# Mixing weights loaded from Pool's queue; inverse stage unrolled, with one mode load per image and terms made in pieces

### Which function is being tuned?

```python
x_ft = jnp.fft.rfft2(x)
top = jnp.einsum('bixy,ioxy->boxy', x_ft[:, :, :m1, :m2], w1)      # m1 = m2 = 32, complex, 64 x 64 channels
bot = jnp.einsum('bixy,ioxy->boxy', x_ft[:, :, -m1:, :m2], w2)
out_ft = zeros; out_ft[:, :, :m1, :m2] = top; out_ft[:, :, -m1:, :m2] = bot
return jnp.fft.irfft2(out_ft, s=(h, w))
...
x = x + _L1_conv_ref(_gn(x), ...)
```

### Which lines change?

The weights of the mixing stage, real and imaginary, are issued from Pool's queue with their own semaphores; SyncE's queue keeps the modes, ScalarE's queue the stores. In the inverse stage all loops are unrolled. An image's mixed modes are loaded once, into one of two buffers, in one DMA of 128 partitions (the first image's from ScalarE's queue, the others from SyncE's queue, asked for between the loads of the groups). The copy with swapped halves is not loaded any more; VectorE makes the imaginary terms across the halves with factor 1 or -1 in four pieces, ScalarE the others in four pieces, between the pairs of the image before. SyncE waits for the store of a buffer itself; Pool issues stores without waiting for earlier ones.

```diff
+            p_loaded = [sem(f"mode_weights{i}") for i in range(2)]
...
+            PIECES = 4
+            PC = C // PIECES
+            SAME_AT = {8 + 2 * k: k for k in range(PIECES)}
+            CROSS_AT = {8: (0, 0), 11: (0, 1), 14: (1, 0), 17: (1, 1)}
...
                 @block.sync
                 def _(sp):
                     for s in range(2):
-                        with sp.Fori(0, NCH // 2) as i:
+                        for cw in range(NCH):
+                            j = cw % 2
+                            sp.wait_ge(mixed, 2 * (s * NCH + cw) + 2)
+                            pos = cw * MC if s == 0 else KX * M2 - MC - cw * MC
+                            sp.dma_start(XM[j][:, :, :], xm[:, :, pos:pos + MC]).then_inc(w_loaded[j], 16)
+                        if s == 0:
+                            for n in ("irow", "icol"):
+                                sp.dma_start(*T[n]).then_inc(tab, 16)
+                    def x_load(t):
+                        c, c0 = B - 1 - t // NG, group_at(t % NG)
+                        for a in (1, 0):
+                            sp.dma_start(XW[t % NX][:, a, :, :].rearrange("p c w -> p (c w)"),
+                                         x1_rows[a * P:(a + 1) * P, c // 2, c % 2, c0 * W:(c0 + CG) * W]
+                                         ).then_inc(loaded[t % NX], 16)
+                    def y_load(i):
+                        if i >= 2:
+                            sp.wait_ge(same_done, PIECES * (i - 1))
+                            sp.wait_ge(cross_done, 4 * (i - 1))
+                        if i == 1:
                             for j in range(2):
-                                sp.wait_ge(mixed, (i * 2 + j) * 2 + 2 * NCH * s + 2)
-                                cw = i * 2 + j
-                                sp.dma_start(WT[j][0:P:2, :, :],
-                                             views[s][0][:, :, bass.ds(cw * MC, MC)]).then_inc(w_loaded[j], 16)
-                                pos = cw * MC if s == 0 else cw * (-MC) + (KX * M2 - MC)
-                                sp.dma_start(XM[j][:, :, :], xm[:, :, bass.ds(pos, MC)]).then_inc(w_loaded[j], 16)
-                        if s == 0:
-                            for n in ("irow", "icol", "sign"):
-                                sp.dma_start(*T[n]).then_inc(tab, 16)
-                    def x_load(i, j, g):
-                        c0 = group_at(g)
-                        for a in (1, 0):
-                            sp.dma_start(XW[g % NX][:, a, :, :].rearrange("p c w -> p (c w)"),
-                                         x1_rows[a * P:(a + 1) * P, bass.ds(i * -1 + (NQ - 1), 1), 1 - j,
-                                                 c0 * W:(c0 + CG) * W].rearrange("p b k -> p (b k)")
-                                         ).then_inc(loaded[g % NX], 16)
-                    for g in range(KEPT):
-                        sp.sem_inc(loaded[g], 32)
+                                sp.wait_ge(y_stored[j], 2 * NCH * 64 + 16)
+                        c = B - 1 - i
+                        sp.dma_start(YA[i % 2][:, :, :], yd[2 * c:2 * c + 2, :, :, :].rearrange("q k m c -> (q k) m c")
+                                     ).then_inc(y_loaded[i % 2], 16)
                     sp.wait_ge(mixed, 2 * 2 * NCH + 2)
-                    for g in range(KEPT, IN_W0):
-                        x_load(0, 0, g)
-                    for j in range(2):
-                        sp.wait_ge(y_stored[j], 2 * NCH * 64 + 16)
-                    def body(i, first):
-                        for j in range(2):
-                            sp.wait_ge(y_ready, i * 2 + j + 1)
-                            for n, dst in enumerate((YA, YB)):
-                                for half in range(2):
-                                    q = half if n == 0 else 1 - half
-                                    sp.dma_start(dst[half * C:(half + 1) * C, :, :],
-                                                 yd[bass.ds(batch(i, j) * 2 + q, 1), :, :, :]
-                                                 .rearrange("q k m c -> (q k) m c")).then_inc(y_loaded, 16)
-                            for g in range(NG):
-                                G0 = j * NG + g
-                                if first and G0 < IN_W0:
-                                    continue
-                                sp.wait_ge(x_free, i * (2 * NG) + G0 + 1)
-                                x_load(i, j, g)
-                    body(0, True)
-                    with sp.Fori(1, B // 2) as i:
-                        body(i, False)
+                    for t in range(KEPT, IN_W0):
+                        x_load(t)
+                    sp.wait_ge(mixed, 4 * NCH + 4)
+                    for t in range(IN_W0, B * NG):
+                        if t >= NX:
+                            sp.wait_ge(stored[t % NX], t // NX * 32)
+                        x_load(t)
+                        if t == IN_W0 or t % NG == 3 and 0 < t // NG < B - 1:
+                            y_load(t // NG + 1)
...
-                                pe.wait_ge(w_loaded[j], i * 48 + NCH // 2 * 48 * s + 48)
+                                pe.wait_ge(w_loaded[j], i * 16 + NCH // 2 * 16 * s + 16)
+                                pe.wait_ge(p_loaded[j], i * 32 + NCH // 2 * 32 * s + 32)
...
-                    pe.sem_inc(row_done, 2 * NR)
-                    pe.sem_inc(col_done, 2)
-                    pe.wait_ge(tab, 48)
-                    with pe.Fori(0, B // 2) as i:
-                        def rows(n):
-                            j, o = n // NR, group_at(n % NR // 4) + n % 4 * 2
-                            if n % NR == 0:
-                                pe.wait_ge(y_ready, i * 2 + j + 2)
-                            pe.wait_ge(row_out, i * (2 * NR) + n + 1)
-                            nc.tensor.matmul(bank(6 + n % 2, W),
-                                             YY[j][:, o:o + 2, :, :].rearrange("p o r k -> p (o r k)"),
-                                             irow, start=True, stop=True).then_inc(row_done, 1)
-                        def cols(n):
-                            pe.wait_ge(row_out, i * (2 * NR) + 2 + n + 1)
-                            pe.wait_ge(added, i * (2 * NR) + n + 1)
-                            for a in range(2):
-                                last = nc.tensor.matmul(bank(n % 2 * 2 + a), TS[n % 2][:, a * P:(a + 1) * P], icol,
-                                                        start=True, stop=True)
-                            last.then_inc(col_done, 1)
-                        rows(0)
-                        for n in range(2 * NR):
-                            if n + 1 < 2 * NR:
-                                rows(n + 1)
-                            cols(n)
+                    pe.wait_ge(tab, 32)
+                    def rows(n):
+                        i, o = n // NR, group_at(n % NR // 4) + n % 4 * 2
+                        if n % NR == 0:
+                            pe.wait_ge(same_done, PIECES * (i + 1))
+                            pe.wait_ge(cross_done, 4 * (i + 1))
+                        if n >= 2:
+                            pe.wait_ge(row_out, n - 1)
+                        nc.tensor.matmul(bank(6 + n % 2, W),
+                                         YY[i % 2][:, o:o + 2, :, :].rearrange("p o r k -> p (o r k)"),
+                                         irow, start=True, stop=True).then_inc(row_done, 1)
+                    def cols(n):
+                        pe.wait_ge(row_out, n + 1)
+                        if n >= 2:
+                            pe.wait_ge(added, n - 1)
+                        for a in range(2):
+                            last = nc.tensor.matmul(bank(n % 2 * 2 + a), TS[n % 2][:, a * P:(a + 1) * P], icol,
+                                                    start=True, stop=True)
+                        last.then_inc(col_done, 1)
+                    rows(0)
+                    for n in range(B * NR):
+                        if n + 1 < B * NR:
+                            rows(n + 1)
+                        cols(n)
...
-                    def imag(s, cw, j):
-                        act.dma_start(WT[j][1:P:2, :, :], views[s][1][:, :, bass.ds(cw * MC, MC)]
-                                      ).then_inc(w_loaded[j], 16)
-                    imag(0, 0, 0)
-                    imag(0, 1, 1)
...
-                                if h == 1:
-                                    if not final:
-                                        imag(s, i * 2 + j + 2, j)
-                                    elif s == 0:
-                                        imag(1, j, j)
...
-                    act.wait_ge(tab, 48)
-                    with act.Fori(0, B // 2) as i:
-                        for j in range(2):
-                            act.wait_ge(y_mean, i * 2 + j + 1)
-                            act.wait_ge(row_done, i * (2 * NR) + j * NR + NR)
```

(120 more changed lines are left out.)

### What does the profiler show before the change?

How to read it: one execution, slowest core, us unless ns; L and a number is a source line. 1 busy time by engine, 2 the same in 40 slices (tenths; PEclk the granted TensorE clock), 3 DMA queues, 4 the chain that set the end, 5 groups by cost and what they waited for, 6 DMA issues and landing times. The chain is left out here.

```text
span 2854.3 us, 38655 instructions
## 1 busy us (share of the span) xinstructions
PE 2229.2 (78%) x15026; PEld 1350.0 (47%) x15026; DVE 1712.9 (60%) x1672; ACT 1318.2 (46%) x1546; POOL 530.4 (19%) x411
## 2 busy tenths in 40 slices
PE   0000099999999999979999999927676989899874
PEld 0000033333333333339999999926663444444442
DVE  8999889999999999962333333310002545445442
ACT  1111279888988988855555444400002222221220
POOL 1000123553563464310000000000000111111112
PEclk9999999999999999989999999968898999999997
DMA  9999869999999999967777766489999999999999
GB/s 400 431 432 421 313 222 343 340 346 342 353 344 335 346 347 334 344 253 282 265 266 266 260 257 257 142 296 362 370 390 285 412 403 400 406 388 411 410 380 393
DMA packets 470459, 966.45 MB, mean 339 GB/s; under 512 B 14416, under 2 KB 391808, under 8 KB 424992
## 3 DMA queue, kind: packets, MB, share of 16 engines
q1 hardware_dynamic: 264784, 636.45, 60.3%
q10 hardware_dynamic: 169984, 192.95, 19.9%
q0 software_dynamic: 35536, 134.84, 12.1%
HBM read 670.59 MB, written 293.60 MB: 338 GB/s over the span
## 5 line engine op out<-in xcount | busy, mean ns | idle before, releaser
L471 PE MATMUL psum<-mix_u,wcur 128*64 128x512 f32 x2048 | 880.9, 592 | 1.3 <-DVE mix_u L565 1.3
L471 PE MATMUL psum<-mix_v,wcur 128*64 128x512 f32 x2048 | 880.9, 592 | 0.0
L471 PEld LDWEIGHTS psum<-mix_u,wcur 128*64 128x64 f32 x2048 | 277.3, 136 | 591.0 <-issue 569.8
L1193 PE MATMUL psum<-tab_irow_icol_sign,inv_t 128*128 128x512 f32 x1024 | 493.4, 606 | 10.8 <-DVE weights_or_rows L1288 10.8
L1288 DVE TENSOR_TENSOR weights_or_rows<-weights_or_rows,psum 128x1024 f32<-128x1024 f32 x224 | 273.0, 1221 | 256.2 <-PE psum L1193 232.8
L1024 DVE COPY fwd_cols<-psum 128x544 f32<-128x544 f32 x128 | 141.9, 1108 | 395.1 <-PE psum L818 395.1
L818 PE MATMUL psum<-tab_frow_fcol_both_ident,fwd_x 128*128 128x128 f32 x3072 | 352.1, 276 | 2.9 <-DMA fwd_x<-x_scratch 2.9
L383 POOL COPY mix_v<-mix_u 64x2321 f32<-64x2321 f32 x128 | 345.7, 2700 | 27.1 <-PE psum L471 19.2
L818 PEld LDWEIGHTS psum<-tab_frow_fcol_both_ident,fwd_x 128*128 128x128 f32 x3072 | 348.2, 193 | 4.2 <-DMA fwd_x<-x_scratch 3.0
L722 DVE SCALAR_TENSOR_TENSOR tiles<-psum,pcur,tiles 128x2048 f32<-128x2048 f32 x128 | 300.5, 2348 | 31.9 <-PE psum L471 31.6
L510 ACT ACTIVATE tiles<-tiles,pcur 128x2048 f32<-128x2048 f32 x128 | 268.0, 2095 | 106.7 <-DVE tiles L729 99.0
(11 more groups left out here) (185 smaller groups left out, 1639.5 us busy)
## 6 DMA issues: line engine op xcount, KB each, us to landing
mix_u<-x SPq DMA_DIRECT2D x120, 1280.0 KB, 9.3
tiles<-x SPq DMA_DIRECT2D x64, 2048.0 KB, 12.4
x_scratch<-tiles ACTq DMA_DIRECT2D x128, 1024.0 KB, 9.0
weights_or_rows<-x_scratch SPq DMA_DIRECT2D x112, 1024.0 KB, 10.8
out<-weights_or_rows POOLq DMA_DIRECT2D x112, 1024.0 KB, 15.7
fwd_x<-x_scratch SPq DMA_DIRECT2D x96, 1024.0 KB, 6.8
x_tile<-x_scratch SPq DMA_DIRECT2D x46, 1024.0 KB, 8.9
weights_or_rows<-L_conv_w_real SPq DMA_DIRECT2D x8, 4096.0 KB, 31.6
```

The lines of the kernel that those rows point to most:

```text
L471: last = nc.tensor.matmul(bank(k * 4 + q, 512, C, e * C), wcur[j][:, e, m * C:(m + 1) * C], taps[e][:, r0:r0 + 2, m:m + W], start=(m == 0) ...
L1193: last = nc.tensor.matmul(bank(n % 2 * 2 + a), TS[n % 2][:, a * P:(a + 1) * P], icol, start=True, stop=True)
```

### How fast was the old version?

| what | value |
|---|---|
| time, median of 3 runs | 2855.75 us (2850.55 to 2856.43) |
| profiled execution, its time | 2856.01 us |
| profiled execution, span | 2854.3 us |
| TensorE (PE) busy | 2229.2 us, 78% |
| VectorE (DVE) busy | 1712.9 us, 60% |
| ScalarE (ACT) busy | 1318.2 us, 46% |
| GpSimd (POOL) busy | 530.4 us, 19% |
| DMA moved | 966.45 MB, mean 339 GB/s |
| q1 (SyncE's queue) | 636.45 MB |
| q10 (ScalarE's queue) | 192.95 MB |
| q0 (Pool's queue, software) | 134.84 MB |

### What happened to the run time?

The kernel now needs 1.7% less time.

| | before | after |
|---|---|---|
| time, median | 2853.15 us (4 runs, 2849.77 to 2856.43) | 2803.95 us (4 runs, 2802.82 to 2809.89) |
| ratio, 95% interval | | 0.9832, 0.9812 to 0.9852 |
| span of the profiled execution | 2854.3 us | 2808.1 us |
| bytes moved | 966.45 MB | 958.23 MB |
| TensorE busy | 2229.2 us | 2221.9 us |

The account below looks back on a forecast made before the run. The prediction took DMA to bound both the mixing and inverse stages. Gains of 18 + 8 + 6 us in the inverse stage and 5 us in mixing gave 37 us, so about 2819 us, range 2795 to 2848 us.

Parts of the forecast that it names:

- Bytes, 18 us forecast: Inverse stage: modes loaded once per image, 8.4 MB less; 20 us at 415 GB/s, 18 us for seven images in the saturated part.
- Dips, 8 us forecast: Inverse stage: dips to 321 to 372 GB/s after half-width loads cost about 20 us against 416; 8 us expected back.
- Start, 6 us forecast: Start of the inverse stage: first image's terms made on two engines and a single mode load save about 6 us.
- Mixing, 5 us forecast: Mixing stage: weights move to Pool's queue, no byte removed; only low slices, idle and a few dips, give some 5 us.
- Issuing costs little: Mixing stage: Pool issues the 8192 runs of one chunk in an estimated 7 us, beside some 31 us between chunks.
- the feared 42 us per chunk: Mixing rival: Pool's descriptors feed engines slower, 42 us instead of 31 per chunk, 88 us more, near 2907 us; slower 0.09.
- Unrolling cost little: Inverse stage: unrolling the loops adds instruction fetches, held to be small; no size in us given.
- Removing TensorE's pauses between images brings nothing: Inverse stage: later images' bubbles on TensorE lie hidden under the DMA, so removing them brings nothing more.
- Stores no longer in pairs bring nothing: Inverse stage: stores no longer wait in pairs, which moves no bytes; no gain counted.

### Why was the prediction right?

The prediction was 2819 us, 2795 to 2848 us, with faster at 0.86. Measured: 2803.95 us against 2853.15. The direction and the bound, DMA, were right; the gain was 49 us instead of 37, inside the range, since two terms were much too small and the others held roughly.

**The main cause** of the gain is the mode loads of the inverse stage. That stage shortened by 35.7 us in the traces, of 52.1 us in all the stretches that changed. Putting back the second megabyte per image, in full width, made it 15.2 us longer; splitting the same bytes into four loads of 64 partitions, as the kernel before had them, made it 13.5 us longer still. Together 28.7 of 35.7 us (24.9 us by the medians of the runs). The rest of the gain is 11.7 us in mixing, 4.7 us ahead of the first row product, and 7.0 us more in the inverse stage, of which an estimated 6.5 us are stops of the DMA engines that are gone.

- *Bytes, 18 us forecast.* Seven images load 1 MB less while the DMA engines are saturated. Measured 15.2 us. The step was right and 3 us too large: the engines were not saturated at the start of the stage, where part of the added load costs nothing.
- *Dips, 8 us forecast.* The forecast saw dips from 416 down to 321 GB/s after the half-width loads, worth about 20 us, and gave the change 8 of them without a reason for that share. This term was mis-sized: all of them went. Cut from the first row product to the end into 40 slices, the 34 in the middle lose an estimated 19.9 us against 416 GB/s in the kernel before and nothing after the change (414 to 422 GB/s). With the half-width loads back alone they lose 10.8 us, slices of 361 to 395 GB/s return, and the stage is 13.5 us longer. So somewhat more than half of the dips came from these loads. Most of the rest had another cause, by the trace: two stops of the DMA engines, described below. The forecast had put these down to the loads as well.
- *Start, 6 us forecast.* The first terms were expected earlier by a shorter load and by pieces on two engines. From mixing's last copy to the first row product it is 22.1 us instead of 26.8, so 4.7 us. Right, and 1.3 us too large; 3.2 us of it are the terms themselves, made on two engines.
- *Mixing, 5 us forecast.* The step said that the move to Pool's queue "removes no byte", and so left only the low slices to gain. No byte went, but the rate rose: 404 instead of about 386 GB/s on the plateau, and the stage took 260.8 us instead of 272.5, 11.7 us less. This is the other mis-sized term. With all weights put back on SyncE's queue and ScalarE's left to the stores, the stage took 267.2 us at about 386 GB/s; with them on SyncE's and ScalarE's queues, 268.7 us. So 6.4 to 7.9 us (4.2 to 7.7 by the medians) belong to Pool's queue, which moved the weights in packets of 4 KB instead of 1 KB; that the packets are the reason is not isolated. The remaining 3.8 us came also without it, 3.3 of them in the first chunk; what else of the rewritten issue order gave them was not tried.
- *Issuing costs little.* An estimated 7 us per chunk was given for 8192 runs on Pool. Two weight loads occupied Pool for 1.62 to 1.80 us each, so under 4 us per chunk, and the feared 42 us per chunk did not come about. Unrolling cost little too: the two instruction queues moved 2.38 MB instead of 2.21.
- *Removing TensorE's pauses between images brings nothing.* Making the terms ahead did not remove them: TensorE waited 45.4 us in seven stretches, because the mode load landed late. With all of an image's terms made at the end of the image before it stood 39.9 us in seven pauses, and the stage took 642.8 us against 643.7. So the time of the terms does not matter, as forecast; that pauses cost nothing fits the rate of 413 to 421 GB/s, but no run was without them.
- *Stores no longer in pairs bring nothing.* With Pool again waiting, ahead of each store, for the one two groups earlier, the stage took 644.1 us. Right for the pairs, but the old order held one more wait, which by the trace did cost time.

**The other 7 us of the inverse stage.** With the half-width loads back the stage took 672.4 us, the kernel before 679.4, for the same bytes (269.17 and 269.34 MB after the first row product). Late terms and paired stores, each alone, do not give these 7.0 us. The trace of the kernel before shows where an estimated 6.5 us of them went. Pool's loop took two images at a time and ended by waiting for the store that it had just issued; only then did it give back the last group buffer and go on. SyncE could issue no more group loads, and once that store had landed nothing was left to move. At the end of the second and third round the DMA engines stopped (Pool's and SyncE's issues at the second; busy tenths and GB/s, 40 slices of 0.6 us, 2516 to 2540 us and 2696 to 2720 us):

```profile
2516.61 1.76 POOL L1300 DMA_DIRECT2D out<-weights_or_rows  x2 [11.40 <-DMA out<-weights_or_rows]
2537.06 1.76 POOL L1300 DMA_DIRECT2D out<-x_tile  x2 [18.68 <-DVE weights_or_rows L1288]
...
2537.20 2.52 SPq L1135 DMA_DIRECT2D mixed_or_halves<-modes_out  x4
```

```profile
DMA  9999999999999999999999999999999600094999
GB/s 403 396 416 416 382 430 492 396 403 423 410 396 430 478 382 437 423 416 430 396 430 410 444 423 382 464 396 416 457 382 382 239 21 0 0 218 177 382 396 410
...
DMA  9999999999999999999999999998510000949989
GB/s 416 410 382 416 430 423 430 423 389 416 464 410 410 444 389 369 437 444 437 403 423 396 437 444 430 457 416 369 218 55 20 14 0 0 218 123 396 396 341 410
```

The slices from 239 to 177 and from 218 to 123 GB/s lose 2.7 and 3.9 us against 416. After the change SyncE waits for the stores itself and Pool never waits for one inside the stage: no slice of 0.6 us from 2220 to 2776 us is under 230 GB/s. With the half-width loads back, which leaves the new order of stores, the lowest is one of 198. The cause is read from the trace; no run put this wait back alone. The forecast had counted the DMA engines as busy in every slice, but its slices were 17 us long and hid stops of 2 to 4 us.

### What carries over to other kernels?

Where the DMA engines are busy all the time, their busy share does not tell how good the transfers are: look at GB/s beside it, and ask of each dip which load was just issued. Look at a dip in slices of under 1 us before it is given one cause: some of these were slow transfers at full busy share, others short stops behind a wait at the end of a loop. Size a dip by what it costs against the plateau, and expect all of it back when its causes go. Beside a saturated DMA, making work ready earlier on a compute engine bought nothing; removing bytes and loading 128 partitions in one transfer instead of two halves did. A wait for the store just issued, at the end of a loop, is worth looking for: here the trace puts 6.5 us on it.

### What was not expected of the hardware?

Pool's queue moved the weights faster than the hardware queues did: packets of 4 KB (67.11 MB in 16640) and a plateau of 404 GB/s, against 1 KB and about 386. Whether the packets or another trait of that queue made it was not isolated. The Trainium skill, page "DMA: Bandwidth & Descriptors", section "Rules for kernel authors", says that spreading DMAs over the three issuers for bandwidth does not help, since they share the same 16 engines. For the two hardware queues this case agrees (one queue 267.2 us, two 268.7 us); for Pool's queue and these short runs the measurement differs, and it decides: 260.8 us.

Loads of 512 KB over 64 partitions, issued four in a row, slow the traffic beside them at an unchanged busy share: 266 to 369 GB/s in most slices of 0.6 us for some 12 us, against 416.
